# A transformer block on one core: the last attention round in two halves of the queries, the first split's casts on ScalarE, eight token slots, and the last projection pair ahead of the expert tiles

## The chip, the core and the metric

The kernel runs on one core of a Trainium2 chip. The metric is the device time of one execution in microseconds (us). TensorE is written PE here, VectorE DVE, ScalarE ACT, GpSimd POOL and the queue of SyncE SP, as the profile writes them. Each of them works through its own instructions in the order in which they stand, and semaphores tie the engines together.

## What is computed

The input is 4 sequences of 512 tokens with 128 features (2048 tokens). Each token is normalized; the result goes through an attention with 16 heads of 8 features and, beside it, through a mixture of 8 experts of which each token takes 2.

```python
xn = _layernorm(x, axis=-1)
x = x + attention(xn, ...) + experts(xn, ...)

# attention: keys and values come from a latent of 32 features
latent_kv = (k + v) @ W_down_kv
k_rec = latent_kv @ W_up_k
v_rec = latent_kv @ W_up_v
scores = einsum('bhqd,bhkd->bhqk', qh, kh) * scale
scores = scores * exp(-0.0001 * abs(q_place - k_place))
attn = softmax(scores, axis=-1)
out = einsum('bhqk,bhkd->bhqd', attn, vh)   # then @ Wo

# experts: the two best of 8, each with 512 hidden features
y = gelu(x @ W1[e].T + b1[e]) @ W2[e].T + b2[e]
out = out + cw[:, None] * y                 # then + x and a layernorm
```

## The kernel before

**Three stages.** First (to about 29 us) the tokens are loaded, normalized and turned, the router picks experts, and queries and keys are projected for the four sequences (batches): `project(b)` on PE makes queries (side 0) and keys (side 1) of batch b. Second (about 29 to 109 us) the tokens, sorted by expert, go through the experts in 39 work tiles of 128 tokens (`WORK`). Third (about 109 us to the end) comes attention.

**A work tile** (loop over `WORK` in each engine's block). POOL issues a gather of the tile's tokens (an indirect DMA, L409) into one of `X_SLOTS` slots and may issue gather i only when tile i - `X_SLOTS` is turned (`xT_psum`). PE turns the tile (`turn_places`, L758), ACT copies it (`keep_tokens`, L1032), PE multiplies it with the first expert matrix (`widen`, L769), ACT applies gelu (`widened`, L1025, four instructions), PE multiplies with the second matrix (`narrow`, L780), and DVE adds the bias (`add_bias`, L1247). The matrices of the tile's expert are copied from `panels` to `panel` (`load_panel`): for tiles 0 and 1 on ACT (L1016), for the others on DVE (L1181). `project(3)` stands between the first tiles on PE: side 0 behind the first turning, side 1 behind the second.

**Splitting.** Queries and keys are multiplied by a decay factor and split into three bf16 parts, so that bf16 matmuls keep the precision. For the first batch POOL does this in ten steps (`split_step`) among its gathers, one step behind every second gather from the fifth on: product, cast, difference, cast, difference, once for `RIGHT` (queries) and once for `KEYS`. ACT squares queries and keys for a test of their size (`square_row`, eight instructions behind tiles 1 to 8).

**Attention** runs over 128 units in 8 rounds of 16. A unit is one pair of heads, one tile of 128 keys and all 512 queries: PE computes the scores of the two heads (`scores`, two matmuls into two PSUM banks, L837), DVE multiplies a part of them by a factor that mends the folded decay (`mend`, L1324, 128 or 256 of the 512 queries of both heads), ACT takes the exponential of both banks in one instruction (L1062), and PE multiplies two units' results with the values of four heads (`outputs`, one duo is two units, eight records, L863), four units behind the scores. Three score slots of two banks each circulate: `scores(n)` waits for the exponential of unit n - 3.

Behind a round DVE turns the sums back (`take_heads`, L1329), inverts the softmax sums (`invert_sums`, L1334), divides (`divide_heads`, L1341), and for every second round turns the quotients (`turn_back`, L1347). PE then projects (`project_part`, L874, in the places of the table `PROJECT_PARTS`, keyed by unit), and DVE adds the projection to the experts' result `z` (`add_part`, L1353, places of `ADD_PARTS`). For the last batch this stands behind all units: `take_heads` over 512 queries, one inversion, one division, two turnings, the projection in two halves (L895), two additions (L1392) and two stores by SP. `z` of a batch is finished by POOL (`finish_rest`, L471 to L476; semaphore `rest_ready`).

## Time and profile before

| what | value |
|---|---|
| median of 3 runs | 241.21 us (240.38 to 241.77) |
| the profiled execution | 240.92 us, of it span 239.3 us |
| granted clock of TensorE, mean | 0.974 of full speed |
| PE busy | 220.7 us (92%) |
| ACT busy | 195.4 us (82%) |
| POOL busy | 188.6 us (79%) |
| DVE busy | 175.9 us (73%) |
| chain that ended last, by engine | PE 52%, ACT 25%, DVE 10%, issue 8%, DMA 4% |

The profile is of one execution; its span begins with the first instruction and ends with the last. The busy shares are means over three stages with different limits. The chain that ended last is read backwards from the last instruction: in each step to whatever released it.

### The profile page before, as it was taken

The numbers are of one execution on the slowest core, as the hardware profiler recorded it, in microseconds if no ns is written. First come the engines' busy times: TensorE is split into PE (matmuls) and PEld (weight loads), VectorE is DVE, ScalarE is ACT, GpSimd is POOL, SyncE is SP. The second block draws the span as 40 slices with busy tenths as digits, with TensorE's granted clock in tenths as the row PEclk, the third lists the DMA queues.
The fourth block names the chain that finished last, engine by engine and source line by source line (L and its number), as shares of the span: only waits on it lengthen the run. The fifth ranks groups of instructions, "written<-read, shape, count | busy, mean of one in ns | idle before, by whom it ended". The sixth has DMA issues, their size and how long they took to land.

```text
span 239.3 us, 4978 instructions
## 1 busy us (share of the span) xinstructions
PE 220.7 (92%) x1656; PEld 120.5 (50%) x1656; DVE 175.9 (73%) x408; ACT 195.4 (82%) x372; POOL 188.6 (79%) x201
## 2 busy tenths in 40 slices
PE   8999699999999999998999899999988999999963
PEld 3954589999999999983321111211111131131302
DVE  1779648788897687776667868776797787878652
ACT  2497779966667677778999899999999999999950
POOL 7660588888887766995999999999899999999700
PEclk9979979999999999999999999999999999999995
DMA  6998214673247545605950147610475001001011
GB/s 197 467 416 313 75 45 171 244 259 109 72 120 215 151 121 150 192 27 166 249 127 22 33 101 200 171 39 22 132 197 154 14 0 48 0 0 48 1 44 51
DMA packets 18765, 30.88 MB, mean 129 GB/s; under 512 B 3104, under 2 KB 15296, under 8 KB 18480
## 3 DMA queue, kind: packets, MB, share of 16 engines
q1 hardware_dynamic: 16128, 25.61, 32.9%
q0 software_dynamic: 2272, 4.66, 7.9%
q8 instruction: 15, 0.25, 0.5%
q10 hardware_dynamic: 336, 0.25, 0.4%
q14 instruction: 14, 0.11, 0.2%
HBM read 13.27 MB, written 4.65 MB: 75 GB/s over the span
## 4 chain that ended last, share of the span: by engine, by line
PE 52%; ACT 25%; DVE 10%; issue 8%; DMA 4%; SPq 1%
ACT shared L1062 24%; PE ps L769 15%; PE ps L780 15%; PE ps L863 8%; PE ps L837 5%; DMA x_sb<-x_tiles 3%; DVE ps L1324 2%; PE ps L758 2%; DVE qT_sb L1341 2%; PE ps L874 2%; PE ps L680 2%; DMA shared<-xn_scr,source_i 1%; PE ps L700 1%; PE ps L895 1%; PE ps L671 1%
## 5 line engine op out<-in xcount | busy, mean ns | idle before, releaser
L1062 ACT ACTIVATE shared<-ps 128x1024 f32<-128x1024 f32 x128 | 119.1, 1075 | 3.3 <-DVE ps L1324 2.9
L1324 DVE TENSOR_TENSOR ps<-ps,mend_sb 128x256 f32<-128x256 f32 (+1 forms) x128 | 69.5, 561 | 29.1 <-PE ps L837 27.2
L863 PE MATMUL ps<-shared,v_sb 128*18 128x512 f32 x512 | 67.4, 598 | 0.6 <-ACT shared L1062 0.6
L409 POOL DMA_INDIRECT shared<-xn_scr,source_i x39 | 49.2, 1261 | 21.9 <-DVE source_i L1163 9.5
L1025 ACT ACTIVATE shared<-ps,shared 128x128 f32<-128x128 f32 x156 | 44.6, 369 | 18.5 <-PE ps L769 16.7
L837 PE MATMUL ps<-stacked 64*128 64x512 bf16 x256 | 49.2, 386 | 8.9 <-ACT shared L1062 4.0
L837 PEld LDWEIGHTS ps<-stacked 64*128 64x128 bf16 x256 | 12.2, 93 | 77.4 <-ACT shared L1062 72.1
L769 PE MATMUL ps<-shared 128*128 128x128 f32 x312 | 42.2, 279 | 0.2 <-issue 0.2
L1181 DVE COPY shared<-panels 128x1156 f32 x37 | 34.1, 921 | 10.3 <-DVE y_rows L1247 5.6
L780 PE MATMUL ps<-shared 128*128 128x128 f32 x312 | 41.4, 276 | 0.0
L769 PEld LDWEIGHTS ps<-shared 128*128 128x128 f32 x312 | 39.1, 196 | 2.0 <-issue 1.0
L780 PEld LDWEIGHTS ps<-shared 128*128 128x128 f32 x312 | 38.0, 192 | 0.5 <-issue 0.5
L418 POOL DMA_INDIRECT panels<-y_scr,y_row x32 | 31.6, 986 | 7.2 <-issue 4.5
L863 PEld LDWEIGHTS ps<-shared,v_sb 128*18 128x18 f32 x512 | 8.6, 96 | 16.5 <-issue 15.0
L1247 DVE TENSOR_TENSOR y_rows<-ps,shared 128x128 f32<-128x128 f32 x39 | 11.0, 283 | 3.3 <-PE ps L780 3.0
L1032 ACT COPY shared<-ps 128x128 f32<-128x128 f32 x39 | 11.0, 281 | 2.7 <-PE ps L758 2.4
L758 PE MATMUL ps<-chain_sb,shared 128*128 128x128 f32 x39 | 11.0, 281 | 1.9 <-DMA shared<-xn_scr,source_i 1.9
L471 POOL TENSOR_SCALAR panels<-x_sb,mv,rstd 128x128 f32<-128x128 f32 x16 | 12.6, 803 | 0.0
L427 POOL TENSOR_TENSOR panels<-panels,top 128x512 f32<-128x512 f32 x8 | 8.5, 1070 | 0.1
L1329 DVE STREAM_TRANSPOSE out_heads<-ps 128x256 f32<-128x256 f32 (+1 forms) x15 | 6.9, 458 | 1.9 <-PE ps L863 1.9
L1341 DVE TENSOR_TENSOR qT_sb<-out_heads,inv_fast 128x256 f32<-128x256 f32 x8 | 7.9, 990 | 0.0
L1089 DVE BATCH_NORM_STATS2 stats<-x_sb 128x6 f32<-128x128 f32 x16 | 3.4, 279 | 5.7 <-DMA x_sb<-x_tiles 5.7
(182 smaller groups left out, 243.6 us busy)
## 6 DMA issues: line engine op xcount, KB each, us to landing
panels<-weights SPq DMA_DIRECT2D x1, 4624.0 KB, 17.7
stacked<-parts SPq DMA_DIRECT2D x36, 128.0 KB, 3.3
stacked<-early SPq DMA_DIRECT2D x36, 128.0 KB, 3.2
stacked<-stacked SPq DMA_DIRECT2D x4, 768.0 KB, 4.1
y_scr<-y_rows SPq DMA_DIRECT2D x19, 128.0 KB
x_sb<-x_tiles SPq DMA_DIRECT2D x4, 256.0 KB, 4.7
xn_scr<-x_sb SPq DMA_DIRECT2D x2, 512.0 KB, 6.0
panels<-x_tiles SPq DMA_DIRECT2D x1, 1024.0 KB
```

The lines of the kernel that those rows point to most:

```text
L409: nc.gpsimd.indirect_dma_start(x_rows[:, i % X_SLOTS, :], None, xn_scr, bass.IndirectOffsetOnAxis(ap=source_i[:, i:i + 1], axis=0)).then_i ...
L418: nc.gpsimd.indirect_dma_start(gathered[:, c, t, :], None, y_scr, bass.IndirectOffsetOnAxis(ap=y_row[:, at:at + 1], axis=0)).then_inc(y_ba ...
L758: nc.tensor.transpose(ps[:, 4 + i % 2, 0:P], x_rows[:, i % X_SLOTS, :], ident).then_inc(xT_psum, 1)
L769: last = nc.tensor.matmul(ps[:, s, c * P:(c + 1) * P], panel[:, i % 4, c * P:(c + 1) * P], x_cols[:, s, :], start=True, stop=True)
L780: last = nc.tensor.matmul(ps[:, Y_BANKS[i % 2], 0:D], hidden_of(i)[:, c, :], panel[:, i % 4, F + c * D:F + (c + 1) * D], start=(c == 0), s ...
L837: last = nc.tensor.matmul(ps[:, score_bank(n) + head, :], stacked[rows, b % 2, KEYS, pair, tile * P:(tile + 1) * P], stacked[rows, b % 2, ...
L863: last = nc.tensor.matmul(ps[32 * g:32 * g + 2 * VW, out_bank(round), :], v_flat[:, at:at + 2 * VW], probs_fast[:, duo % DUO_SLOTS, g // 2 ...
L1025: last = nc.scalar.activation(hidden_of(i)[:, c, :], ps[:, i % 2, c * P:(c + 1) * P], ACT.Gelu, bias=panel[:, i % 4, 2 * F + D + c:2 * F + ...
L1062: nc.scalar.activation(probs_fast[:, duo % DUO_SLOTS, couple, :, :], ps[:, score_bank(n):score_bank(n) + 2, :], ACT.Exp).then_inc(fast_pro ...
L1181: nc.vector.tensor_copy(panel[:, i % 4:i % 4 + 1, :], panels[:, bass.ds(e, 1), :]).then_inc(panel_ready, 1)
L1324: nc.vector.tensor_tensor(both, both, mend_sb[:, mends].unsqueeze(1).to_broadcast([P, 2, mends.stop - mends.start]), ALU.mult).then_inc(fa ...
L1341: nc.vector.tensor_tensor(into, turned[:, :, 0:2 * VW].rearrange("p c (a w) -> p c a w", a=2)[:, :, :, 0:HD], inv_fast[:].unsqueeze(3).to_ ...
```

## The change

Four edits, in words, and then in code.

1. **Last round** (units 112 to 127, from `LATE_FROM`): a unit is now one half of the queries (256), one tile of keys and both pairs of heads of a group; units 112 to 119 are the first half, 120 to 127 the second. Scores take four matmuls of 256 columns instead of two of 512, the exponential is as large as before, and outputs take eight matmuls of 256 columns for a duo instead of four of 512 (`outputs_late`). Half of the units need no mending (`mended`); the others have twice the elements. The first half's taking, inverting, dividing, turning and projecting stands among the second half's units. The projection of batch 2 and its additions stand earlier (119 and 120, 121 and 122). Behind the units PE runs four products of no use (`IDLE[2]`) before the last half's projection.
2. **Casts**: the four casts of the first batch's split go from POOL to ACT (`cast_part`), behind tiles 5, 8, 14 and 17; POOL's other six steps stand behind gathers 6, 9, 13, 15, 18 and 22. The squares keep clear of the first two casts.
3. **Slots**: `X_SLOTS` is 8 instead of 4.
4. **Start of the tiles**: `project(3)` stands as a whole behind the values, ahead of the first turning; the matrices of tile 1 are copied by DVE, ahead of its `keep_rows(3)`, instead of by ACT.

```diff
-X_SLOTS = 4
+X_SLOTS = 8
...
-        PROJECT_PARTS = {91: (0, 0), 93: (0, 1), 107: (1, 0), 109: (1, 1), 123: (2, 0), 125: (2, 1)}
+        PROJECT_PARTS = {91: (0, 0), 93: (0, 1), 107: (1, 0), 109: (1, 1), 119: (2, 0), 120: (2, 1)}
...
-        ADD_PARTS = {95: (0, 0), 96: (0, 1), 113: (1, 0), 114: (1, 1), 126: (2, 0), 127: (2, 1)}
+        ADD_PARTS = {95: (0, 0), 96: (0, 1), 113: (1, 0), 114: (1, 1), 121: (2, 0), 122: (2, 1)}
...
-        LAST_PROJECTION = (3, 4)
+        LAST_PROJECTION = (6, 4)
         HALF = S // 2
+        LATE_BANKS = (6, 7)
+        LATE_FROM = UNITS - ROUND_UNITS
+        LATE_TAKE, LATE_DIVIDE, LATE_BACK, LATE_PROJECT = 124, 125, 126, 128
...
-        IDLE = (10, 3)
+        IDLE = (10, 3, 4)
...
-        FIRST_SPLIT_AT = 4
+        FIRST_SPLIT = {6: 0, 9: 2, 13: 4, 15: 5, 18: 7, 22: 9}
+        CASTS_AT = {5: (RIGHT, 0), 8: (RIGHT, 1), 14: (KEYS, 0), 17: (KEYS, 1)}
...
             values(0)
             values(1)
+            project(B - 1)
...
-                if n < 2:
-                    project(B - 1, (n,))
...
+                    if n >= LATE_FROM:
+                        half, group, tile = late_unit(n)
+                        fold, queries = folding(tile), slice(half * HALF, (half + 1) * HALF)
+                        for couple in range(2):
+                            pair = (2 * group + couple) % COUPLES
+                            for head in range(2):
+                                rows = slice(head * HEAD_ROWS, (head + 1) * HEAD_ROWS)
+                                last = nc.tensor.matmul(ps[:, score_bank(n) + head, couple * HALF:(couple + 1) * HALF],
+                                                        stacked[rows, b % 2, KEYS, pair, tile * P:(tile + 1) * P],
+                                                        stacked[rows, b % 2, fold, pair, queries], start=True, stop=True)
+                        last.then_inc(fast_scores, 1)
+                        return
...
+                def outputs_late(duo):
+                    if duo == LATE_FROM // 2:
+                        bank_free(ROUNDS - 1)
+                    elif duo == LATE_FROM // 2 + QT:
+                        pe.wait_ge(out_ready, 2 * (B - 1))
+                    for couple in range(2):
+                        pe.wait_ge(fast_probs, 2 * duo + couple + 1)
...
-                for half in range(2):
-                    pe.wait_ge(attnT_ready, 2 * B - 1 + half)
...
+                    if n == LATE_PROJECT:
+                        project_last(0)
+                idle_products(IDLE[2])
+                project_last(1)
...
+            def cast_part(kind, part):
+                act.wait_ge(pool_step, 2 * (kind == KEYS) + part + 1)
+                nc.scalar.copy(parts[0][:, kind, part, :], folded[:]).then_inc(parts_ready[kind], 1)
...
             keep_tokens(0)
-            load_panel(1)
...
-                    act.wait_ge(fast_fixed, n + 1)
+                    if mended(n):
+                        act.wait_ge(fast_fixed, mends_until(n))
+                    else:
+                        act.wait_ge(fast_scores, n + 1)
...
             keep_values(0)
             keep_values(1)
+            load_panel(1)
             keep_rows(3)
```

What this does to the order is seen at three places. On PE at the start of the work tiles stood, before (L688 are the values, L680 `project`, L758 a turning, L769 `widen`, L780 `narrow`):

```order
L688 MATMUL ps<-wvl,early 128x128 x3
L758 MATMUL ps<-chain_sb,shared 128x128 [waits v_ready0,x_tile_in0]
L680 MATMUL ps<-late,rest_sb 128x512 [waits qk_ready1,xnT_ready]
L769 MATMUL ps<-shared 128x128 [waits source_ready,panel_ready,xT_read]
L769 MATMUL ps<-shared 128x128 x3
L758 MATMUL ps<-chain_sb,shared 128x128 [waits v_ready1,x_tile_in1]
L680 MATMUL ps<-late,wk_rec 128x512 [waits qk_ready1,xnT_ready]
L769 MATMUL ps<-shared 128x128 [waits source_ready,panel_ready,xT_read]
```

and there stands now (L709, L701, L780 and L791 are the same four functions):

```order
L709 MATMUL ps<-wvl,early 128x128 x3
L701 MATMUL ps<-late,rest_sb 128x512 [waits qk_ready1,xnT_ready]
L701 MATMUL ps<-late,wk_rec 128x512 [waits qk_ready1]
L780 MATMUL ps<-chain_sb,shared 128x128 [waits v_ready0,x_tile_in0]
L791 MATMUL ps<-shared 128x128 [waits source_ready,panel_ready,xT_read]
L791 MATMUL ps<-shared 128x128 x3
L780 MATMUL ps<-chain_sb,shared 128x128 [waits v_ready1,x_tile_in1]
L791 MATMUL ps<-shared 128x128 [waits source_ready,panel_ready,xT_read]
```

Both sides of `project(3)` moved from behind the first two turnings to ahead of them, in front of the wait for the first gather (`x_tile_in0`).

On DVE the end of the attention stage was, before (L1324 are mends, L1353 and L1392 additions, the L1329 row takes 512 queries):

```order
L1324 TENSOR_TENSOR ps<-ps,mend_sb 128x2x128 [waits fast_scores]
L1353 TENSOR_TENSOR panels<-ps,panels 128x256 [waits rest_ready,wo_psum]
L1329 STREAM_TRANSPOSE out_heads<-ps 128x512 [waits fast_used]
L1334 RECIPROCAL inv_fast<-out_heads 128x32 [waits fast_heads]
L1341 TENSOR_TENSOR qT_sb<-out_heads,inv_fast 128x16x16 [waits fast_inverse]
L1347 STREAM_TRANSPOSE kT_sb<-qT_sb 128x256 [waits fast_done] x2
L1392 TENSOR_TENSOR panels<-ps,panels 128x256 [waits wo_psum,rest_ready]
L1392 TENSOR_TENSOR panels<-ps,panels 128x256 [waits wo_psum]
```

and is now (L1401 are mends, L1429 takes 256 queries, L1460 and L1448 are additions):

```order
L1460 TENSOR_TENSOR panels<-ps,panels 128x256 [waits rest_ready,wo_psum]
L1401 TENSOR_TENSOR ps<-ps,mend_sb 128x4x128 [waits fast_scores]
L1429 STREAM_TRANSPOSE out_heads<-ps 128x256 [waits fast_used,fast_done]
L1435 RECIPROCAL inv_fast<-out_heads 128x16 [waits fast_heads]
L1441 TENSOR_TENSOR qT_sb<-out_heads,inv_fast 128x8x16 [waits fast_inverse]
L1401 TENSOR_TENSOR ps<-ps,mend_sb 128x1024 [waits fast_scores]
L1454 STREAM_TRANSPOSE kT_sb<-qT_sb 128x256 [waits fast_done]
L1401 TENSOR_TENSOR ps<-ps,mend_sb 128x4x128 [waits fast_scores]
L1448 TENSOR_TENSOR panels<-ps,panels 128x256 [waits wo_psum,rest_ready]
L1429 STREAM_TRANSPOSE out_heads<-ps 128x256 [waits fast_used,fast_done]
L1435 RECIPROCAL inv_fast<-out_heads 128x16 [waits fast_heads]
L1441 TENSOR_TENSOR qT_sb<-out_heads,inv_fast 128x8x16 [waits fast_inverse]
```

The first half's taking, reciprocal, division and turning moved in front of the last two mends; behind the units only the second half's are left, and one turning (L1454) and one addition (L1448) behind these.

On PE the projection of batch 2 (L874 before, L933 now) now stands at units 119 and 120 (L862 are scores, L912 late outputs):

```order
L862 MATMUL ps<-stacked 128x256 x3
L933 MATMUL ps<-rest_sb,kT_sb 128x128 [waits fast_heads,attnT_ready]
L933 MATMUL ps<-rest_sb,kT_sb 128x128
L862 MATMUL ps<-stacked 128x256 [waits fast_probs]
L862 MATMUL ps<-stacked 128x256 x3
L912 MATMUL ps<-shared,v_sb 18x256 [waits fast_probs]
L912 MATMUL ps<-shared,v_sb 18x256 x3
L912 MATMUL ps<-shared,v_sb 18x256 [waits fast_probs]
L912 MATMUL ps<-shared,v_sb 18x256 x3
L933 MATMUL ps<-rest_sb,kT_sb 128x128 [waits attnT_ready]
```

The scores of unit 120 now stand behind a projection that waits for DVE's taking of round 6 (`fast_heads`).

## Rows read from the trace of the kernel before

**Rows 1.** Start of the tiles on PE: start us, us, engine, line, operation, [idle before]
```profile
28.77 0.33 PE L758 MATMUL ps<-chain_sb,shared 128*128 128x128 f32 x1 [1.91 <-DMA shared<-xn_scr,source_i]
28.93 1.80 PE L680 MATMUL ps<-late,rest_sb 128*128 128x512 f32 x2
30.53 1.92 PE L769 MATMUL ps<-shared 128*128 128x128 f32 x8
...
34.33 1.06 PE L780 MATMUL ps<-shared 128*128 128x128 f32 x8
...
41.07 0.27 PE L758 MATMUL ps<-chain_sb,shared 128*128 128x128 f32 x1
```

**Rows 2.** Two stretches: span, busy time by engine, then PEclk, DMA share, GB/s
```profile
29.00:31.00 2.00, 2.00 (x6) 0.97 (x6) 0.23 (x1) 1.42 (x2) 1.56 (x2) 0.51 0.23 66
234.00:236.50 2.50, 1.96 (x8) 1.66 (x8) 1.00 (x3) 0.00 (x0) 0.00 (x0) 0.50 0.03 7
```

**Rows 3.** ACT in the first work tiles
```profile
32.67 0.27 ACT L1032 COPY shared<-ps 128x128 f32<-128x128 f32 x1 [1.74 <-PE ps L758]
32.83 1.15 ACT L1025 ACTIVATE shared<-ps,shared 128x128 f32<-128x128 f32 x4
33.84 0.66 ACT L987 ACTIVATE early<-qT_sb 128x512 bf16<-128x512 f32 x1
```

**Rows 4.** POOL's gathers 0, 2 and 6
```profile
25.77 1.34 POOL L409 DMA_INDIRECT shared<-xn_scr,source_i  x1 [9.45 <-DVE source_i L1163]
...
28.67 0.95 POOL L409 DMA_INDIRECT shared<-xn_scr,source_i  x1 [0.30 <-issue]
...
34.87 1.34 POOL L409 DMA_INDIRECT shared<-xn_scr,source_i  x1 [0.30 <-issue]
```

**Rows 5.** The chain that ended last, in the work tiles: start us, us, what
```profile
65.05 0.89 PE ps L769 x8
...
66.95 0.89 PE ps L769 x8
```

**Rows 6.** ACT in the attention stage
```profile
202.01 10.21 ACT L1062 ACTIVATE shared<-ps 128x1024 f32<-128x1024 f32 x11
...
214.44 12.94 ACT L1062 ACTIVATE shared<-ps 128x1024 f32<-128x1024 f32 x14
```

**Rows 7.** The chain that ended last, where two units' scores and a duo's outputs follow
```profile
117.02 0.54 PE ps L837 x4
117.56 0.98 PE ps L863 x8
```

**Rows 8.** Mends of both sizes on DVE
```profile
215.49 0.43 DVE L1324 TENSOR_TENSOR ps<-ps,mend_sb 128x256 f32<-128x256 f32 x1 [0.41 <-PE ps L837]
...
216.16 0.69 DVE L1324 TENSOR_TENSOR ps<-ps,mend_sb 128x512 f32<-128x512 f32 x1
```

**Rows 9.** The end of the chain that ended last
```profile
229.59 1.03 ACT shared L1062
...
230.67 1.10 PE ps L863 x8
...
231.79 0.73 DVE out_heads L1329
...
232.93 0.43 DVE qT_sb L1341
...
233.38 0.46 DVE kT_sb L1347
...
236.00 0.42 DVE panels L1392
```

**Rows 10.** Projections on PE: half of batch 2, and the last batch
```profile
224.47 0.71 PE L874 MATMUL ps<-rest_sb,kT_sb 128*128 128x128 f32 x4
...
233.88 2.08 PE L895 MATMUL ps<-rest_sb,kT_sb 128*128 128x128 f32 x8 [2.16 <-DVE kT_sb L1347]
```

**Rows 11.** POOL's last instruction, the end of `finish_rest` of the last batch
```profile
224.46 1.27 POOL L476 TENSOR_TENSOR panels<-panels 128x512 f32<-128x512 f32 x1
```

More of the change, by code:

```diff
@@ L886, in _ @@
                     if 0 <= duo < DUOS and not odd:
-                        outputs(duo)
+                        if 2 * duo < LATE_FROM:
+                            outputs(duo)
+                        else:
+                            outputs_late(duo)
                     if n in VALUE_PARTS:
```

109 lines of the change are left out of this document (86 added, 23 removed).

## The prediction

> **What bounds the kernel now.** I read the chain that ended last first, then the timelines of the engines at its two ends, then the granted clock there. The chain has three parts. In the work tiles it is PE alone: widening and narrowing follow each other without a gap, eight passes in 0.89 us, one tile per 65.05 to 66.95 = 1.90 us [rows 5]. In attention it is ACT: eleven exponentials in 10.21 us, so one per 0.92 us ((10.21 - 1.03)/10) [rows 6]; two units' scores and a duo's outputs need 0.54 + 0.98 = 1.52 us of PE [rows 7] against 1.84 us of ACT, so PE has 0.3 us to spare per duo. Behind the last exponential a chain of single steps runs with nothing beside it, from 230.62 to the end of the last addition at 236.42, which is 5.80 us [rows 9]. So an edit pays at the entry to the tiles, in the loss of ACT's rhythm, or in that tail; work taken from POOL or moved between engines inside the tiles pays nothing by itself.
>
> The entry shows a hole: PE idles 1.91 us before the first turning, which waits for the first gather, and then runs a half of `project(3)` in 1.80 us and the first widening in 1.92 us [rows 1], where a widening otherwise takes 0.89. [...] ACT meanwhile waits 1.74 us for the second turning [rows 3].
>
> **The change, part by part.**
>
> *Start of the tiles.* The values end at 28.77 - 1.91 = 26.86. Both sides of `project(3)` now stand there; a side took 1.80 us at half clock, so 0.90 at full: 26.86 to 28.66, inside the wait that ends at 28.77. Their inputs wait for nothing new: the same engines made them long before. Then, at full clock: turning 0.27 [rows 1], copy 0.27 [rows 3], widening from 29.4 to 30.5 (1.06 as the narrowing's row has it). Gather 0 landed 28.77 - 25.77 = 3.0 us after its issue [rows 4]; gather 1 stands one step of 0.95 + 0.30 us ahead of gather 2's 28.67, at 27.4, and lands at 30.4, so the second turning starts at 30.45. Its copy ends at 31.0, the gelu of tile 0 starts 0.16 behind the copy's start and takes 1.15 [rows 3]: done at 32.1. The first narrowing starts there, before at 34.33 [rows 1]: **-2.2 us**, which the PE-bound tiles carry to the end. The matrices of tile 1 come from DVE in that time; DVE had nothing to do there but wait for `project(3)`. Bounds: 2.4 if the steps overlap better; 0.5 if the clock falls all the same (0.86 lost on the first widening, about as much on the second).
>
> [...] The row: a gather's issue takes 0.95 us beside an idle DVE and 1.34 beside its panel copies [rows 4]; with 0.39 more, gather 2 lands at 32.06 instead of 31.67, its turning was due at 31.9, so 0.2 us would go: 2.0. [...] If a gather waits out the whole copy, 1156 columns at 1.02 ns (the slope between the two mends [rows 8]) are an estimate of 1.2 us: gather 2 would land at 32.9, and 2.2 shrinks to 1.3. I take the row, rounded into the 2.2, and keep the rest as a rival.
>
> *Casts.* Each is one instruction of 512 columns, costed as the square of that size, 0.66 us. In a tile ACT starts copy, gelu and square at 32.67, 32.83 and 33.84 and ends the last at 34.50: 1.83 of the 1.90 us that PE takes [rows 3, 5]. Casts stand in tiles without a square, so they cost nothing; without that cover four would cost 2.6. ACT now waits for POOL at each cast, and gelu stands behind it: POOL's product must be done. POOL has seven gathers at 1.25 us from 25.77 on and the product done by about 36, the first cast is due behind tile 4's gelu at 32.1 + 4 x 1.9 = 39.7, and the later pairs keep some 3 us between them by the same steps. POOL in turn waits for the cast with gathers queued behind. Gather 6 was issued 41.07 - 34.87 = 6.2 us ahead of its turning [rows 1, 4], with 3.0 to land: 3.2 to spare, 1.0 when PE comes 2.2 earlier, and POOL wins up to four casts on top. Nothing gained, nothing lost.
>
> *Eight slots.* They let POOL issue gathers earlier; no turning but the first waits for one, so 0. SP's stores and stackings are paced by tiles and move with them.
>
> *Tail.* Behind the last exponential only one couple of half width is left: a duo of full width holds PE 0.98 and is done 1.10 after its start [rows 7, 9], so 0.49 + 0.12 = 0.61. Taking 256 columns costs as the turning, 0.46 instead of 0.73. The reciprocal took 232.93 - 231.79 - 0.73 = 0.41 with its waits; for half as many sums between 0.2 and 0.41, I take 0.30. The division of 128 columns instead of 256 is 0.43 - 0.13 = 0.30, the turning 0.46, the projection 0.71 [rows 10], the addition 0.42 [rows 9]. With 0.2 of handing over: 0.61 + 0.46 + 0.30 + 0.30 + 0.46 + 0.71 + 0.42 + 0.2 = 3.46 instead of 5.80: **-2.3 us**. The four idle products are 512 columns of bf16 like scores, of which two pairs take 0.54 [rows 7]; one after another about 1 us, while DVE needs 1.6, so they delay nothing and leave PE 0.6 us idle. Before it idled 2.16 us and projected at clock 0.50 [rows 2, 10], 1.04 us a half; if that happened again, 0.33 would be lost. The first half's projection and addition fall into the last exponentials' time. POOL's last step ended at 225.73 [rows 11] and moves with the tiles to 223.5; the first addition that needs it stands behind the last mend, at about 228. Batch 2's `z` is done a whole `finish_rest` earlier than that, and its additions come five units, 4.6 us, earlier than before; if that is too early, DVE waits there with unit 122's mend behind it, which B holds.
>
> *The round itself.* Work per unit is nearly as before: scores keep their columns, outputs too, eight mends with twice the columns replace sixteen. But a 1024-column mend takes 0.69 + 512 x 1.02 ns = 1.21 instead of 0.69 us [rows 8], and it lies between a unit's scores and its exponential. There are four (units 113, 117, 122, 126). Unit 113's scores stand behind outputs of 0.98 us on PE; 117's mend stands behind a taking; PE at unit 119 waits with batch 2's projection until DVE took round 6 behind that mend; 122's mend stands behind an addition that waits for both halves of that projection. Those three I let show in full, 3 x 0.52 = 1.56, since ACT, running without gaps, can't make up for it; 126 follows two unmended units and hides. In turn the round's present loss goes: from 214.44 sixteen exponentials later is 214.44 + 16 x 0.92 = 229.16, and the last starts at 229.59 [rows 6, 9], 0.43 late, behind the projections at 123 and 125. Sum **+1.1 us**; bounds -0.4 (no stall shows) and +2.6 (four stalls, and 0.9 more where PE and DVE wait for each other).
>
> *Sum.* -2.2 - 2.3 + 1.1 = -3.4 on the profiled execution's 240.92: 237.5 us. That execution lies 0.3 below the median of the runs, 241.21; I leave the forecast at 237.5.
>
> **The rivals.**
>
> *A, forecast*: 237.5, own range 236.6 to 238.5. Chance 0.60.
>
> *B, the halves eat themselves up*: the stalls of the round reach 2.6 and the tail's 2.3 is gone; only the start is left: 240.92 - 2.2 + 0.3 = 239.0. For it: PE has only 0.3 us to spare per duo, and the change makes it wait for DVE, which now works for two halves at once. Against: each stall has a named cause and only four mends are long. Chance 0.17.
>
> *C, the start pays half*: the clock falls although the hole is filled, or a gather waits out the copy: the start gives 0.5 to 1.3, so 238.4 to 239.2. Against: PE is busy from 26.86 to 28.66 where it idled. Chance 0.10, half of it for the copy, which the rows bear out only to a third.
>
> *D, no stall shows*: -2.2 - 2.3 - 0.4 = 236.0. Chance 0.06.
>
> *E, slower: half-width matmuls do not take half the time.* Place: PE in the last round. If eight matmuls of 256 columns took 2 x 0.98 and the scores twice 0.54, a duo would need 3.0 us instead of ACT's 1.84, and eight duos 9.6 more: about 247. It decides from where a half-width set of outputs costs 0.87 instead of 0.49: then a duo has 2 x 0.87 + 0.54 = 2.28, and 8 x 0.44 = 3.5 eats the gain. Against: eight passes of 128 columns take 0.89 [rows 5], 0.11 each, a quarter of the 0.45 to 0.49 that a wave of 512 takes here, so time follows columns. Chance 0.04.
>
> *F, nothing happens*: gains and stalls cancel, 240 to 241. Chance 0.03.
>
> **Numbers.** This kernel's runs lie up to 0.6% apart, and 0.5%, 1.2 us, is about what can be told from no change. A, D, most of B and C are faster by more: 0.89; same 0.06; slower 0.05. The range reaches from D, 236.0, to the far end of C and B with a little more of the stalls, 239.6; outside remain E, F, and the ends of B.
>
> **What would show it.** Right: PE's idle time before the first turning is under 0.4 us, the clock between 29 and 31 is full, and the first narrowing starts near 32.1; tile period still 1.90; no wait of ACT for POOL at a cast; exponentials of units 113, 117 and 122 about half a microsecond late each, the last exponential 1.1 later relative to the first than before; from its end to the last addition 3.5 us, projection at full clock. Wrong: a widening of 1.9 us at the start, turnings waiting for gathers around tiles 8 to 24, PE without idle time through units 112 to 127, or an exponential waiting for DVE more than four times in the round.

## The result and the profile after

The changed kernel takes 241.91 us (median of 20 runs), the kernel before 240.83 beside it: ratio 1.0032, 95% interval 1.0017 to 1.0047. It is 0.3% slower, where 237.5 was forecast. The profiled execution takes 241.62 us, its span is 240.0.

The table sets the stages side by side. Each figure is a start in us, but for the last column, which is an end; a tile stands for its narrowing, a unit for its exponential. All are counted from the issue of gather 0 (25.77 in the trace before, 25.72 after), since that issue lies anywhere from 25.59 us (e6) to 26.65 (e1) in the traces. Later tables use the same columns without the last.

| kernel | narrowing of tile 0 | tile 10 | tile 16 | tile 35 | tile 38 | first exponential | unit 112 | last exponential | end of the last addition |
|---|---|---|---|---|---|---|---|---|---|
| before | 8.56 | 28.64 | 40.01 | 76.41 | 82.31 | 82.83 | 189.59 | 203.82 | 210.65 |
| after | 6.40 | 26.40 | 39.88 | 77.52 | 84.48 | 85.00 | 191.70 | 206.81 | 211.42 |
| after - before | -2.16 | -2.24 | -0.13 | +1.11 | +2.17 | +2.17 | +2.11 | +2.99 | +0.77 |

Read along the last row: 2.2 us are won at the start and held to tile 10; 2.1 are lost from tile 10 to 16, 1.2 from 16 to 35 (all of it at tiles 32 to 35), 1.1 at tile 36; attention keeps the distance; the last round costs 0.9, and behind the last exponential 2.2 come back (6.83 us before, 4.61 after, both counted from its start). Start, round and tail came as forecast. The work tiles lost 4.4 us that no step of the forecast had.

The start, PE's rows of the trace after (they answer to [rows 1]), and a window that answers to the first of [rows 2]:

```profile
26.64 1.02 PE L701 MATMUL ps<-late,rest_sb 128*128 128x512 f32 x2
27.50 1.02 PE L701 MATMUL ps<-late,wk_rec 128*128 128x512 f32 x2
28.71 0.33 PE L780 MATMUL ps<-chain_sb,shared 128*128 128x128 f32 x1 [0.18 <-ACT shared L1081]
29.39 1.16 PE L791 MATMUL ps<-shared 128*128 128x128 f32 x8 [0.35 <-ACT shared L1097]
...
32.12 1.10 PE L802 MATMUL ps<-shared 128*128 128x128 f32 x8
```

```profile
29.00:31.00 2.00, 1.30 (x10) 1.03 (x9) 2.00 (x4) 0.57 (x3) 1.69 (x2) 1.00 0.23 66
```

Both sides of `project(3)` fill the hole, PE idles 0.18 us before the first turning, the granted clock is 1.00 in this window (0.51 before, where PE had idled 1.91 us ahead of it), the first widening takes 1.16 instead of 1.92, and the first narrowing starts at 32.12.

Now the tiles that lose. POOL, DVE and PE at tiles 11 to 15 in the trace after. L431 is a gather, L412, L398 and L406 are steps of POOL's first split, L1249 is DVE's copy of one tile's matrices (its "panel"), and L791 a widening, which needs that copy:

```profile
48.20 1.17 POOL L412 TENSOR_TENSOR parts<-folded,parts 128x512 bf16<-128x512 f32 x1
48.40 1.60 DVE L1249 COPY shared<-panels 128x1156 f32 x1 [0.83 <-DVE y_rows L1316]
...
51.14 0.94 POOL L431 DMA_INDIRECT shared<-xn_scr,source_i  x1 [0.30 <-issue]
...
51.67 2.34 DVE L1249 COPY shared<-panels 128x1156 f32 x1 [0.75 <-DVE y_rows L1316]
52.10 1.28 POOL L398 TENSOR_TENSOR folded<-kT_sb,fold_sb 128x512 f32<-128x512 f32 x1
...
54.11 1.13 PE L791 MATMUL ps<-shared 128*128 128x128 f32 x8 [0.83 <-ACT shared L1097]
54.95 0.76 DVE L1249 COPY shared<-panels 128x1156 f32 x1
...
58.90 1.16 POOL L406 TENSOR_TENSOR folded<-folded,parts 128x512 f32<-128x512 f32 x1 [0.93 <-ACT parts L1077]
59.24 1.44 DVE L1249 COPY shared<-panels 128x1156 f32 x1 [0.46 <-DVE y_rows L1316]
60.21 1.30 POOL L431 DMA_INDIRECT shared<-xn_scr,source_i  x1
...
60.78 1.13 PE L791 MATMUL ps<-shared 128*128 128x128 f32 x8 [0.62 <-ACT shared L1097]
```

The copy takes 0.76 us where nothing holds it up (54.95). At 51.67 it took 2.34: it began under a gather (51.14 to 52.08), POOL's next step followed the gather after 0.02 us and ran to 53.38, and only 0.63 later, at 54.01, was the copy done. The widening of tile 12 starts at 54.11. The row names ScalarE's copy as its releaser, but that one had ended at 51.69; the widening waits for several things, and the one that ended last, at 54.01, is DVE's copy. At 59.24 the same, shorter: the step ends at 60.06, the copy 0.62 later, the widening of tile 15 behind it.

At the end of the tiles POOL's second split (L398 to L412, ten operations) meets DVE's copies and its left split (L1327 to L1341):

```profile
90.56 0.94 POOL L431 DMA_INDIRECT shared<-xn_scr,source_i  x1 [0.30 <-issue]
...
91.29 2.07 DVE L1341 TENSOR_TENSOR parts<-out_heads,parts 128x512 bf16<-128x512 f32 x1
91.52 1.28 POOL L398 TENSOR_TENSOR folded<-qT_sb,fold_sb 128x512 f32<-128x512 f32 x1
...
97.06 1.39 DVE L1332 CAST early<-out_heads 128x512 bf16<-128x512 f32 x1
...
98.79 1.42 DVE L1249 COPY shared<-panels 128x1156 f32 x1
...
103.44 1.58 POOL L412 TENSOR_TENSOR early<-folded,early 128x512 bf16<-128x512 f32 x1
103.92 1.39 DVE L1338 CAST early<-out_heads 128x512 bf16<-128x512 f32 x1
105.65 0.76 DVE L1249 COPY shared<-panels 128x1156 f32 x1
106.51 0.68 PE L791 MATMUL ps<-shared 128*128 128x128 f32 x4 [1.14 <-issue]
```

A cast of 512 columns that takes 0.42 elsewhere takes 1.39, a subtraction 2.07 instead of 0.68. DVE falls behind, the last copy ends at 106.41, and the last widening follows it. With four slots, in the kernel before, POOL issued gather 38 at 96.03 and split behind it; with eight it issues it at 90.56, so the whole split now falls into the tiles.

The tail, the end of the chain that ended last (answers to [rows 9]):

```profile
233.23 1.05 PE ps L912 x16
...
234.37 0.46 DVE out_heads L1429
...
235.47 0.46 DVE kT_sb L1454
...
235.97 0.72 PE ps L923 x4
...
236.72 0.42 DVE panels L1448
```

The last exponential starts at 232.53 and ends at 233.55, the addition at 237.14: 3.59 us, forecast 3.46. The projection at 235.97 takes 0.72 at a granted clock of 1.00 (235.9 to 236.8), where [rows 10] had 2.08 for both halves at 0.50 [rows 2].

One of the four long mends of the last round, and ScalarE's wait for it at unit 122, in the trace after (a mend of 512 columns takes 0.69 in [rows 8]):

```profile
226.62 1.23 DVE L1401 TENSOR_TENSOR ps<-ps,mend_sb 128x1024 f32<-128x1024 f32 x1
...
227.88 5.66 ACT L1131 ACTIVATE shared<-ps 128x1024 f32<-128x1024 f32 x6 [0.28 <-DVE ps L1401]
```

### The profile page after: what moved, and what is told of

It is laid out like the page before. It is cut to its first block, busy times and chain, and to the rows that moved or that the text cites. A ratio compares the mean times of both kernels' runs of the same rounds, so it can differ in the third digit from the quotient of the medians.

```text
span 240.0 us, 5175 instructions
## 1 busy us (share of the span) xinstructions
PE 219.4 (91%) x1756; PEld 120.8 (50%) x1756; DVE 180.4 (75%) x404; ACT 196.4 (82%) x375; POOL 184.9 (77%) x197
## 4 chain that ended last, share of the span: by engine, by line
PE 49%; ACT 23%; DVE 13%; issue 11%; DMA 2%; DVEq 1%; ACTq 0%
ACT shared L1131 21%; PE ps L791 13%; PE ps L802 13%; PE ps L895 7%; PE ps L869 5%; PE ps L912 2%; DMA chain_sb<-chain 2%; DVE ps L1405 2%; PE ps L780 2%; PE ps L933 2%; DVE qT_sb L1422 2%; PE ps L862 1%; PE ps L721 1%; DVE ps L1401 1%; PE ps L649 1%
## 5 line engine op out<-in xcount | busy, mean ns | idle before, releaser
L1405 DVE TENSOR_TENSOR ps<-ps,mend_sb 128x256 f32<-128x256 f32 (+1 forms) x112 | 60.7, 561 | 25.1 <-PE ps L869 23.9
L431 POOL DMA_INDIRECT shared<-xn_scr,source_i x39 | 46.8, 1201 | 20.2 <-DVE source_i L1232 9.5
L1090 ACT ACTIVATE shared<-ps,shared 128x128 f32<-128x128 f32 x156 | 44.6, 370 | 20.2 <-PE ps L791 19.3
L895 PE MATMUL ps<-shared,v_sb 128*18 128x512 f32 x448 | 59.0, 599 | 0.0
L869 PE MATMUL ps<-stacked 64*128 64x512 bf16 x224 | 43.2, 386 | 8.2 <-ACT shared L1131 4.1
L791 PE MATMUL ps<-shared 128*128 128x128 f32 x312 | 41.9, 277 | 3.6 <-ACT shared L1097 2.2
L869 PEld LDWEIGHTS ps<-stacked 64*128 64x128 bf16 x224 | 10.7, 93 | 68.2 <-ACT shared L1131 63.1
L1249 DVE COPY shared<-panels 128x1156 f32 x38 | 34.9, 922 | 10.3 <-DVE y_rows L1316 6.5
L791 PEld LDWEIGHTS ps<-shared 128*128 128x128 f32 x312 | 38.0, 192 | 4.9 <-ACT shared L1097 3.0
L802 PEld LDWEIGHTS ps<-shared 128*128 128x128 f32 x312 | 37.9, 192 | 1.0 <-issue 0.9
L895 PEld LDWEIGHTS ps<-shared,v_sb 128*18 128x18 f32 x448 | 7.5, 96 | 13.2 <-issue 13.2
L780 PE MATMUL ps<-chain_sb,shared 128*128 128x128 f32 x39 | 10.9, 278 | 0.2 <-ACT shared L1081 0.2
L1401 DVE TENSOR_TENSOR ps<-ps,mend_sb 128x512 f32<-128x512 f32 (+1 forms) x8 | 7.7, 959 | 2.0 <-PE ps L862 1.9
L912 PE MATMUL ps<-shared,v_sb 128*18 128x256 f32 x128 | 8.5, 383 | 0.1
```

Source lines behind the costliest of these rows:

```text
L431: nc.gpsimd.indirect_dma_start(x_rows[:, i % X_SLOTS, :], None, xn_scr, bass.IndirectOffsetOnAxis(ap=source_i[:, i:i + 1], axis=0)).then_i ...
L780: nc.tensor.transpose(ps[:, 4 + i % 2, 0:P], x_rows[:, i % X_SLOTS, :], ident).then_inc(xT_psum, 1)
L791: last = nc.tensor.matmul(ps[:, s, c * P:(c + 1) * P], panel[:, i % 4, c * P:(c + 1) * P], x_cols[:, s, :], start=True, stop=True)
L802: last = nc.tensor.matmul(ps[:, Y_BANKS[i % 2], 0:D], hidden_of(i)[:, c, :], panel[:, i % 4, F + c * D:F + (c + 1) * D], start=(c == 0), s ...
L869: last = nc.tensor.matmul(ps[:, score_bank(n) + head, :], stacked[rows, b % 2, KEYS, pair, tile * P:(tile + 1) * P], stacked[rows, b % 2, ...
L895: last = nc.tensor.matmul(ps[32 * g:32 * g + 2 * VW, out_bank(round), :], v_flat[:, at:at + 2 * VW], probs_fast[:, duo % DUO_SLOTS, g // 2 ...
```

## The experiments

**Theory T**: POOL's operations and DVE's operations within SBUF hold each other up; the change moved POOL's steps onto DVE's panel copies, and eight slots moved the second split into the tiles. **Rival R**: DVE's own work paces the tiles, so an earlier start only waits. **Rival K**: ScalarE's casts and the moved steps are the cause. Two of the kernels below, f2 and f2b, leave out most of the first batch's split, so their output is not that of the block; they serve for the times alone. The tables read one traced execution of each kernel, the times given are medians.

First four: undo parts of the change.

```diff
# e1_four_slots
-X_SLOTS = 8
+X_SLOTS = 4
```


> The changed kernel with four token slots instead of eight, all else left. Theory T (POOL's split steps run beside DVE's panel copies and splits, and each lengthens the other; eight slots let POOL reach the second split six microseconds earlier, into the tiles): the 2.3 us lost at tiles 32 to 36 come back, so 239.6 if the losses at tiles 11 and 14 stay, 237.5 if they go too; POOL's second split ends near 107 to 109 instead of 105. Rival R (DVE's work in the tiles is the bound whatever POOL does, and an early start only waits for it): 241.9, no change, and the first exponential again near 110.7. Rival K (ScalarE's casts and the moved steps are the cause): 241.9 too, but with the losses at tiles 11 and 14 and at 32 to 36 as they are.

Measured: 239.47 us, ratio 0.9933 (0.9916 to 0.9949).

```diff
# e2_start_alone: the kernel before, with
             values(1)
+            project(B - 1)
...
-                if n < 2:
-                    project(B - 1, (n,))
...
# and DVE in place of ScalarE for load_panel(1)
```


> The kernel before with the start of the tiles alone: both sides of project(3) behind the values, DVE copies tile 1's matrices. Theory T: 2.2 less than before, 238.6, since POOL's steps stay where they are relative to the turnings; up to 0.5 may go if a step lands on a copy. Rival R: 240.8, the first narrowing 2.2 earlier and the first exponential where it was. Rival K says the same as T.

Measured: 240.81, ratio 0.9988 (0.9973 to 1.0002).

```diff
# e4_start_and_round: after, with
+X_SLOTS = 4
+SQUARES_AT = (1, 2, 3, 4, 5, 6, 7, 8)
+FIRST_SPLIT = {4 + 2 * step: step for step in range(10)}
+CASTS_AT = {}
```


> The changed kernel with four slots and the casts and split steps back on POOL at their former places: what stays is the start and the last round in halves. Theory T and rival K: 2.2 from the start, 1.3 net from round and tail (measured in the changed kernel: tail 2.2 less, round 0.9 more), so 3.5 less than before, 237.3. Rival R: 239.5.

Measured: 239.78, ratio 0.9948 (0.9930 to 0.9965).

```diff
# e6_eight_slots_no_casts: the same with
 X_SLOTS = 8
```


> The changed kernel with eight slots, but the casts and split steps back on POOL at their former places. Theory T: POOL does four operations more, so it reaches the second split some 4 us later than in the changed kernel; most of the loss at tiles 32 to 36 stays or moves to 36 to 38: 239 to 241.5. Rival K: the loss goes, 237.3. Rival R: 241.9.

Measured: 242.16, ratio 1.0050 (1.0025 to 1.0076).

| kernel | tile 0 | 10 | 16 | 35 | 38 | first exp. | unit 112 | last exp. |
|---|---|---|---|---|---|---|---|---|
| e1, four slots | 6.38 | 26.39 | 39.88 | 76.27 | 82.39 | 82.92 | 189.60 | 204.72 |
| e2, start alone | 6.46 | 27.35 | 39.56 | 76.28 | 82.25 | 82.77 | 189.48 | 203.71 |
| e4, start and round | 6.38 | 27.40 | 39.67 | 76.14 | 82.15 | 82.67 | 189.37 | 204.49 |
| e6, eight slots, no casts | 6.45 | 27.22 | 39.57 | 77.34 | 84.79 | 85.31 | 192.00 | 207.11 |

From tile 16 to tile 38 the four-slot kernels take 42.5 to 42.7 us like the kernel before (42.3), those with eight slots 44.6 and 45.2, casts on ScalarE or not. So the late loss is the slots', as T said, and K is out for it; e6's time alone lies nearer to R's 241.9 than to T's 239 to 241.5. But the start alone gained nothing: R's number, and e4 brought only the 1.4 of the last round, R's number too. The trace of e2 shows why, and it is not DVE:

```profile
35.42 1.00 POOL L409 DMA_INDIRECT shared<-xn_scr,source_i  x1 [0.30 <-issue]
36.43 1.08 POOL L381 CAST parts<-folded 128x512 bf16<-128x512 f32 x1
37.67 1.35 POOL L409 DMA_INDIRECT shared<-xn_scr,source_i  x1 [0.17 <-issue]
37.88 0.33 PE L759 MATMUL ps<-chain_sb,shared 128*128 128x128 f32 x1 [0.64 <-DMA shared<-xn_scr,source_i]
```

Where POOL makes the first split's casts too, it works with no pause above 0.31 us (28 to 59 us in e2), its gathers are issued at the times of the kernel before (from gather 11 on within 0.5 us), and PE, two microseconds early, waits for them at two turnings, 0.64 us at 37.88 and 0.47 at 54.77; against the period of 1.90 tile 3 comes 0.86 late and tile 11 0.70. With the casts on ScalarE (e1) tile 10 comes at 26.39 and no gather is late, but then the copies of tiles 11, 12 and 15 meet POOL's steps (1.63, 2.25 and 1.43 us). Two causes, each of which eats most of the start: at tile 16 e2 keeps 0.45 us of it, e1 0.13.

Second four: the second split later, the first split smaller or elsewhere.

```diff
# f1_second_split_held
                 if splits:
+                    pool.wait_ge(xT_psum, 35)
                     split(1)
```


> The changed kernel with its eight slots, but POOL waits for the turning of tile 34 before its second split, as four slots made it wait. Theory T (what costs time at tiles 32 to 36 is the second split running beside DVE's copies and third and fourth left split, not the slots): the 2.2 us lost there come back, DVE's operations after 91 us take their usual 0.7 again, 239.5 like the kernel with four slots. Rival (the slots themselves, by their gathers' traffic or places): no change, 241.9.

Measured: 241.04, ratio 0.9992 (0.9971 to 1.0012). T's 239.5 missed. The split began at 96.01 and still met the copies at 96.80 (1.34) and 103.60 (1.43). Counted from gather 0, its first exponential comes at 83.33, against 82.92 in e1; that explains 0.4 of the 1.6 us between the two medians. The rest isn't in these traces and stays open: the traced execution of f1 took 240.52, 0.5 less than its median, that of e1 240.83, 1.4 more than its own.

```diff
# f2_small_first_split: e1, with
+                cols = 8 if b == 0 else S
-                    nc.gpsimd.tensor_tensor(folded[:], folded[:], into[:, 0, :], ALU.subtract).then_inc(pool_step, 1)
+                    nc.gpsimd.tensor_tensor(folded[:, 0:cols], folded[:, 0:cols], into[:, 0, 0:cols], ALU.subtract).then_inc(pool_step, 1)
...
# the same in the other two steps; behind gather 3 the memory is cleared
```


> The changed kernel with four slots, and POOL's six operations of the first split work on 8 columns instead of 512 (left out: most of the first batch's split; memory that is read is cleared once). Theory T (the first split's operations hold up DVE's copies at tiles 11 and 14): no copy above 1.0 us at 40 to 62 us, nothing lost at tiles 11 and 14, the 2.2 of the start reaches the first exponential, 237.5. Rival R (DVE's own work or the gathers hold the tiles to the old pace): 239.5, the loss at other tiles.

Measured: 240.64, ratio 0.9979 (0.9953 to 1.0004). It tells nothing: clearing the memory held up gather 4 (issued 7.01 us behind gather 0, 5.58 in e1), and the narrowing of tile 4, counted from gather 0, came at 17.31 (before 16.31, changed kernel 14.02). From there to tile 35 nothing was lost, but a PE that is late has room.

```diff
# f4_late_steps_four_slots: four slots, and
+FIRST_SPLIT = {6: 0, 9: 2, 13: 4, 20: 5, 24: 7, 28: 9}
+CASTS_AT = {5: (RIGHT, 0), 8: (RIGHT, 1), 18: (KEYS, 0), 22: (KEYS, 1)}
```


> Four slots, and the three keys steps of the first split moved from gathers 15, 18 and 22 to 20, 24 and 28 (ScalarE's casts of the keys from tiles 14 and 17 to 18 and 22), away from the tiles in which DVE computes the norm checks. Theory T: the copies of tiles 12 and 15 keep 0.76, of the 2.0 lost at tiles 11 and 14 at least 1.5 comes back, 237.9; DVE's copies beside the moved steps are longer but have room. Rival R: 239.5, the loss moves to later tiles.

Measured: 239.32, ratio 0.9915 (0.9884 to 0.9945).

```diff
# f6_late_steps_held: eight slots, the second split held as in f1, and
+FIRST_SPLIT = {6: 0, 9: 2, 13: 4, 22: 5, 26: 7, 30: 9}
+CASTS_AT = {5: (RIGHT, 0), 8: (RIGHT, 1), 18: (KEYS, 0), 22: (KEYS, 1)}
```


> Eight slots, the second split held until tile 34 is turned, and the keys steps of the first split at gathers 22, 26 and 30 (casts at tiles 18 and 22). Theory T: as the four slots with late steps, 237.9, or up to 0.3 less since no gather can be late. Rival R: 239.5 or more.

Measured: 239.90, ratio 0.9939 (0.9915 to 0.9962). Both times are R's (239.5, and 239.5 or more), not T's 237.9. In both the loss at tile 11 is gone as T says, but another place was no better. f6 loses 0.7 us at tiles 5 to 7, where a gather landed late, 0.6 at tile 16, where a small copy of DVE (32x2, at 63.32) waited out a gather's end and a step and took 1.42 instead of 0.16, and 0.9 at tile 36, as its second split was held only to tile 34. In f4 the first of the moved steps met the copy of tile 16, behind a gather as before:

```profile
59.57 0.94 POOL L431 DMA_INDIRECT shared<-xn_scr,source_i  x1 [0.96 <-PE ps L780]
60.14 2.31 DVE L1249 COPY shared<-panels 128x1156 f32 x1
60.52 1.29 POOL L398 TENSOR_TENSOR folded<-kT_sb,fold_sb 128x512 f32<-128x512 f32 x1
...
62.55 1.13 PE L791 MATMUL ps<-shared 128*128 128x128 f32 x8 [1.11 <-ACT shared L1097]
```

The copy at 60.14 ended 0.10 us before its widening (62.45 and 62.55), which waited for it. A later copy of f4, at 77.01, took 2.33 and cost PE nothing: it ended at 79.34 and its widening stood at 80.31, so DVE had 0.97 us of lead. Both copies were long; only the one without lead cost time.

Third four: take the meeting away, not only elsewhere.

```diff
# f2b_small_first_split: f1, with the small steps of f2 (the memory is cleared behind gather 7), and
+FIRST_SPLIT = {8: 0, 11: 2, 14: 4, 16: 5, 19: 7, 22: 9}
+CASTS_AT = {8: (RIGHT, 0), 11: (RIGHT, 1), 14: (KEYS, 0), 17: (KEYS, 1)}
```


> Eight slots, second split held until tile 34 is turned, and POOL's six operations of the first split on 8 columns instead of 512 (left out: most of the first batch's split; the memory is cleared once behind gather 7, so that no gather is late). Theory T: no panel copy above 1.5 us between 43 and 90 us, no loss at any tile from 8 to 35, so the 2.2 of the start arrives whole at tile 35; with 0.6 lost at tile 36 the median is 238.0 to 238.5. Rival R: tile 35 again not more than 0.5 earlier than before, 239.5 to 241.

Measured: 239.01, ratio 0.9909 (0.9873 to 0.9945).

```diff
# g1_steps_behind_copies: after, with
+FIRST_SPLIT = {9: (0, 6), 12: (2, 9), 15: (4, 12), 16: (5, 13), 19: (7, 16), 24: (9, 21)}
+CASTS_AT = {8: (RIGHT, 0), 11: (RIGHT, 1), 15: (KEYS, 0), 18: (KEYS, 1)}
...
                 if i in FIRST_SPLIT:
-                    split_step(0, FIRST_SPLIT[i])
+                    step, panels_done = FIRST_SPLIT[i]
+                    pool.wait_ge(panel_ready, panels_done + 1)
+                    split_step(0, step)
...
                 if splits:
+                    pool.wait_ge(panel_ready, WORK)
                     split(1)
```


> Eight slots; each of POOL's six steps of the first split waits for the end of one of DVE's panel copies (of tiles 6, 9, 12, 13, 16, 21), and the second split for the end of the last copy. Nothing is left out. Theory T: a step that begins as a copy ends is over before the next copy is a third of a microsecond old, so no copy waits out a gather and a step (2.3 us) any more; the loss in tiles 8 to 35 falls below 0.5, that at 36 below that of the kernel before by up to 1; first exponential 2 to 3 us earlier than before, 237 to 238. Rival R: 239.5.

Measured: **236.00**, ratio 0.9774 (0.9749 to 0.9799), 2.3% faster than the kernel before and the fastest of all.

```diff
# g2_four_slots_held: e1, with
                 if splits:
+                    pool.wait_ge(panel_ready, WORK)
                     split(1)
```


> Four slots and the second split held until the last panel copy is done, else as the changed kernel. Theory T: the losses at tiles 11 and 14 stay, the one at tile 36 shrinks by 0.3 to 1.2, so 0.3 to 1.2 less than the kernel with four slots alone: 238.3 to 239.2. If POOL is then late with the first gather of the combination, nothing shows up to 4 us, as the last part that POOL owes is read 5 us after it is done. Rival R: 239.5.

Measured: 238.34, ratio 0.9885 (0.9851 to 0.9920).

```diff
# g3_eight_slots_held: after, with
                 if splits:
+                    pool.wait_ge(panel_ready, WORK)
                     split(1)
```


> Eight slots and the second split held until the last panel copy is done, else as the changed kernel. Theory T: as with four slots held, 238.3 to 239.5, and 1 to 2 less than the version that held it to tile 34, in which two copies near the end still met a step. Rival (the slots themselves): 241.

Measured: 237.72, ratio 0.9863 (0.9825 to 0.9901).

| kernel | tile 0 | 10 | 16 | 35 | 38 | first exp. | unit 112 | last exp. |
|---|---|---|---|---|---|---|---|---|
| f2b, small steps | 6.38 | 26.34 | 37.72 | 74.11 | 80.95 | 81.47 | 188.16 | 203.28 |
| g1, steps behind copies | 6.38 | 26.34 | 38.01 | 74.41 | 79.91 | 80.43 | 185.65 | 200.76 |
| g2, four slots held | 6.39 | 27.24 | 39.88 | 76.27 | 81.78 | 82.30 | 187.51 | 202.63 |
| g3, eight slots held | 6.37 | 26.38 | 39.87 | 76.26 | 81.77 | 82.29 | 187.50 | 202.61 |

f2b speaks for T on the early loss. It has the slots and gathers of f1 and as many casts, some at other tiles, but steps of 0.2 us, some 0.8: the copies of tiles 6 to 19 take 0.76 or 0.77, and the 2.3 us of tile 10 (28.64 - 26.34) are still whole at tile 35 (76.41 - 74.11). R is out: DVE has all its own work there. The median missed T's 238.0 to 238.5 by half a microsecond; at tile 36, where the split held only to tile 34 met three copies (1.29, 1.60 and 1.29 us), 1.0 was lost. Its rows:

```profile
48.28 0.76 DVE L1257 COPY shared<-panels 128x1156 f32 x1 [0.45 <-DVE y_rows L1324]
...
51.16 0.76 DVE L1257 COPY shared<-panels 128x1156 f32 x1 [1.19 <-issue]
...
52.15 0.20 POOL L414 TENSOR_TENSOR parts<-folded,parts 128x8 bf16<-128x8 f32 x1 [1.74 <-ACT parts L1085]
```

g1 does it with the work in place, ScalarE's casts too, so these are not the cause here either. At tile 12 the step now starts when the copy has just ended, and the second split waits 8.57 us for the last copy:

```profile
51.07 1.32 POOL L431 DMA_INDIRECT shared<-xn_scr,source_i  x1 [0.30 <-issue]
51.51 0.76 DVE L1252 COPY shared<-panels 128x1156 f32 x1 [1.19 <-issue]
52.41 1.17 POOL L412 TENSOR_TENSOR parts<-folded,parts 128x512 bf16<-128x512 f32 x1
...
100.68 0.76 DVE L1252 COPY shared<-panels 128x1156 f32 x1 [0.47 <-DVE y_rows L1319]
101.52 1.27 POOL L398 TENSOR_TENSOR folded<-qT_sb,fold_sb 128x512 f32<-128x512 f32 x1 [8.57 <-DVE shared L1252]
```

Not each of the six waits was effective: a step held up further by a cast or gather began later, and the copies at 40.29, 55.59 and 70.30 still took 1.23, 1.38 and 1.80, the first and the last without costing PE anything. g1 keeps 2.0 of the 2.3 us to tile 35. g1 and g3, which differ by the places and waits of the first split's steps and the casts of the first batch, differ by 1.9 us at tile 16 (38.01 and 39.87): the loss at tiles 11 to 15. g2 shows how the causes overlap: its gather 7, issued when e1's was (10.64 and 10.63 behind gather 0), landed only at 15.71 and cost 0.9 at tile 5, but the long copy makes tile 11 wait in both, and it comes at 29.36 in both.

The kernels held to the last copy (g1, g2, g3) also won 1.5 us between the first exponential and unit 112 (106.76 before, 105.2), which no expectation had and for which g1 and g3 came out below theirs (237 to 238, and 238.3 to 239.5). It is the same conflict: DVE's division of the heads against POOL's gather and step. In the kernel before:

```profile
130.88 0.98 POOL L418 DMA_INDIRECT panels<-y_scr,y_row  x1
131.00 0.41 DVE L1324 TENSOR_TENSOR ps<-ps,mend_sb 128x256 f32<-128x256 f32 x1
131.31 2.13 DVE L1341 TENSOR_TENSOR qT_sb<-out_heads,inv_fast 128x256 f32<-128x256 f32 x1
131.88 1.28 POOL L376 TENSOR_TENSOR folded<-qT_sb,fold_sb 128x512 f32<-128x512 f32 x1
...
133.38 1.61 DVE L1324 TENSOR_TENSOR ps<-ps,mend_sb 128x256 f32<-128x256 f32 x3
...
175.62 1.00 POOL L418 DMA_INDIRECT panels<-y_scr,y_row  x1 [0.16 <-issue]
176.09 1.90 DVE L1341 TENSOR_TENSOR qT_sb<-out_heads,inv_fast 128x256 f32<-128x256 f32 x1
176.64 1.05 POOL L427 TENSOR_TENSOR panels<-panels,top 128x512 f32<-128x512 f32 x1
```

The division of unit 24 takes 2.13 us, unit 25's mend stands behind it, and the exponential of unit 25 comes 0.85 later than in the held kernels. The division at 176.09 does the same to units 73 to 75, which lose 0.8 together. The wait for the last copy doesn't order these meetings; it shifts POOL, and the divisions happen to miss its operations. So this part of the gain is luck of timing. The mend at 131.00, which lies in PSUM, keeps its 0.41 under the same gather. Two runs then asked whether this cost lay in the kernel before already, and what casts and slots are worth once the second split is held.

```diff
# h1_before_held: the kernel before, with
                 if splits:
+                    pool.wait_ge(panel_ready, WORK)
                     split(1)
```


> The kernel before with one line more: POOL's second split waits for the last panel copy. If the shared path of POOL and DVE cost time in the kernel before too, tile 36 loses 0.4 instead of 1.3, and the divisions of the first attention rounds, which took up to 2.1 us, meet POOL at another moment (in the held versions of the changed kernel this gave 1.5 between the first exponential and unit 112): 2.4 less, 238.7. If the holding only mends what the eight slots broke, no change, 241.1.

Measured: 239.37, ratio 0.9930 (0.9902 to 0.9957). One line, 1.7 us, between the two cases that were expected (238.7 and 241.1). Its first exponential comes at 82.50 (before 82.83), its last at 201.95 (before 203.82): 0.3 us come from the copies that the wait keeps free, 1.5 from the shifted divisions, of which that of unit 24 is

```profile
131.35 0.61 POOL L387 CAST parts<-folded 128x512 bf16<-128x512 f32 x1
131.43 0.80 DVE L1342 TENSOR_TENSOR qT_sb<-out_heads,inv_fast 128x256 f32<-128x256 f32 x1
```

```diff
# h3_start_round_held: e4, with
                 if splits:
+                    pool.wait_ge(panel_ready, WORK)
                     split(1)
```


> The start and the last round in halves with four slots and POOL's casts and steps at their former places, and the second split held until the last panel copy. If casts on ScalarE and eight slots are worth something once the second split is held, this is slower than the version with both (237.7): 238.0 to 238.5, its turnings of tiles 4 to 12 waiting for gathers as in the start alone. If they are worth nothing, 237.3 to 237.7.

Measured: 237.80, ratio 0.9851 (0.9818 to 0.9883), the same as g3 within the intervals. So, as far as four runs of each can show, casts on ScalarE and eight slots are worth nothing measurable by themselves: h3 loses 1.8 us at tile 5 to a late gather, g3 2.1 at tiles 11 to 15 to long copies. Together with steps that keep off the copies they are worth 1.8 (237.80 against 236.00).

## Why the prediction was wrong, point by point

**The step that failed** is "2.2 us, which the PE-bound tiles carry to the end", with the reading "In the work tiles it is PE alone" and the sentence that rests on it: "work taken from POOL or moved between engines inside the tiles pays nothing by itself", the casts' "Nothing gained, nothing lost" and the slots' "so 0". PE alone bounded the tiles only with the lead that DVE's copies and POOL's gathers had at the old pace. With PE 2.2 earlier both leads were short; and the eight slots brought ten operations of POOL into the tiles. Measured: the tiles cost 4.4 us more than forecast, 2.1 of them at tiles 11 to 15 and 2.3 behind.

**The conflict of POOL and DVE was priced from the wrong side.** The forecast took 0.39 us for a gather beside a copy and kept, as a rival, the case in which the gather waits out the copy. The costly side is DVE's: up to 1.6 us more for a copy that finds POOL at work (2.40 at 92.40 in e6, 0.76 otherwise). The rows stood in the trace before, where copies at 40.14, 47.71 and 52.58 took 1.67, 1.77 and 1.35 instead of 0.76 without costing PE anything: they ended 1.27, 1.67 and 1.48 us before their widenings. In the trace after, the copy at 59.24, which had begun under a step of POOL, was done 0.62 us behind the end of that step; the copy at 51.67 waited out the gather and then POOL's next step too, which had started after it (52.10), and ended 0.63 behind that. What the expectation of h1 calls the shared path is known by such times alone: no run shows what the two engines share.

**Start**: this step was right. It brought 2.2 us, the clock was 1.00, and PE idled 0.18 before the first turning. The part of rival C in which a gather waits out a whole copy did happen, but cheaply. Gather 2's issue (28.61, 1.13 us) ended 0.1 behind the copy of 28.87. That copy took 0.76 us, where the prediction's estimate was 1.2, the issue grew only by 0.19, and the turning at 32.01 waited for nothing.

**Casts**: ScalarE's side was right, it did not wait for POOL. But what they do for the gathers was not seen: without them gathers 5 to 8 are issued 0.9 to 1.3 us later (8.13, 9.54, 11.79 and 13.44 behind gather 0 in e2; 6.97, 8.22, 10.63 and 12.57 in e1) and PE waits for gathers (e2, e4, e6: tile 10 at 27.2 to 27.4 instead of 26.4; with them g2 and f6 had one late landing too). The work was not hidden on POOL, it was on the edge there.

**Slots**: this step was wrong. They cost 2.1 us from tile 16 to 38 (e1 against the changed kernel: 42.5 and 44.6), through POOL's lead and not through a transfer.

**Tail**: this step was right, 2.2 us instead of 2.3. **Round**: nearly right, +0.9 instead of +1.1. The three exponentials named came late, by 0.50 at unit 113, 0.46 at 117, 0.43 at 122, each behind a mend of 1024 columns (1.23 us, forecast 1.21), and 0.6 came back at 124 to 127. B and E did not occur: a duo's 16 half-width outputs take 1.05 us at 233.23, where 1.74 would have decided for E.

**The sum**: in g1 all three terms arrive: -2.2 at tile 0 (8.56 and 6.38), +0.9 in the round (14.23 us from unit 112 to the last exponential before, 15.11), -2.2 in the tail (6.83 us and 4.61); with 0.2 more won in the tiles and 1.5 in attention that makes 5.3 between gather 0 and the end (210.65 and 205.37), and 5.1 in the medians. The 1.5 are no part of the prediction, so g1's time below the forecast does not speak for it. No rival held the case that happened: a gain at the start that is lost to another engine's conflict in the tiles.

## What to carry to other kernels

Before an engine is made earlier, look at the lead of those that feed it, and at the longest time, not the mean, of each of their instructions: a copy of 0.76 us that sometimes takes 1.7 without harm is a warning. Deeper buffers let an engine run ahead (gather 38 was issued at 96.03 with four slots and at 90.56 with eight), also into work of others that it disturbs; ask what it will do with the time, and hold it where it must not go. Where the traces show operations of two engines holding each other up, as POOL's steps and DVE's copies here (2.34 us instead of 0.76), order them by a semaphore: one added wait brought 1.7 us to the kernel before and 4 to the changed one. Of the 4, 2.7 come from the order that it makes, up to the first exponential (85.00 and 82.29); the rest, and 1.5 of the 1.7, from operations further on that happened to miss each other, and another shift may undo that.

## What the hardware showed that was not expected

Whether a panel copy of DVE or a gather of POOL was held up when they met went, in the 16 kept traces, with the moment at which the copy began.

| of the gather still to come as the copy began | what POOL did behind the gather | copies | the copy took, us |
|---|---|---|---|
| 0.87 us or more | anything | 250 | 0.74 to 0.80 |
| 0.24 to 0.43 us | the next gather or step, 0.30 us later or more | 51 | 0.82 to 1.02 |
| 0.29 to 0.30 us | a cast over 512 columns, within 0.01 us | 4 | 0.91 to 0.93 |
| 0.16 us or less | the next gather or step, 0.30 us later or more | 30 | 0.76 to 0.77 |
| 0.07 to 0.51 us | a product or difference over 512 columns, within 0.02 us | 22 | 1.91 to 2.40 in 21, 0.90 in one (e1, 97.41) |
| 0.14 to 0.37 us | in f2 and f2b: a memset or a step over 8 columns, within 0.03 us | 2 and 2 | 2.33 and 2.37; 0.95 and 0.76 |

Beside the 250 early copies it was the gather that ended late: 0.12 to 0.15 us behind the copy, having taken 0.94 to 1.90 us (0.94 to 0.96 in the seven gathers beside which DVE did nothing). Each of the 21 long copies ended 0.63 us behind the product or difference that had started after it. In the trace after the copy took 2.34 and a subtraction 2.07 instead of 0.68; in the trace before a division that met a gather and then a product took 2.13 (0.42 at 232.93, where it met nothing of POOL's).

In 46 places a copy that took over 0.85 us had begun under a step or cast of POOL with a gather next. POOL paused 0.15 to 0.17 us ahead of that gather, as between the step at 58.90 and the gather at 60.21, the copy ended 0.62 or 0.63 behind the step or cast, and the gather took 1.29 to 1.70 us (1.30 at 60.21) instead of 0.94.

Operations with PSUM as one side kept their times beside POOL. Mends that began while POOL worked took 0.40 to 0.43 us over 256 columns (822 of them) and 0.67 to 0.70 over 512 (861), additions of the bias 0.27 to 0.29 (467); those that met nothing of POOL's took 0.42 to 0.43 (14), 0.67 to 0.70 (46) and 0.27 to 0.29 (68).
